# Vision tower with a two-of-sixteen expert layer: experts on every token against experts on gathered pages of tokens

## What was changed

The expert layer no longer runs on every token. The chunks form three groups (3, 3 and 2 chunks). For each chunk VectorE works out where each of a token's two copies goes in a list of 128-row pages, each page belonging to one expert; GpSimd scatters the rows to DRAM with eight indirect DMAs. When all of a group is scattered, its pages (40, 40 and 32, an upper bound that always suffices) are processed four at a time (a quad): loaded, transposed, multiplied by the w1 and w2 of the page's expert (its number is read into a register of TensorE), gated, transposed again, multiplied by w3 and stored to DRAM. At last GpSimd gathers the two rows of every token with eight indirect DMAs a chunk, and VectorE weighs and adds them. The DRAM pages are first filled with zeros by three DMAs (7.34 MB). The hardware loops are unrolled, and the matmuls with `spread` and `fold`, the sums on GpSimd and the dispatch arithmetic are gone. Loops and bookkeeping of semaphores are left out below.

```diff
+GROUPS = ((0, 1, 2), (3, 4, 5), (6, 7))
+QUADS_FROM = ((5, 40, 7), (8, 40, 7), (10, 40, 5))     # step, slot, slots between quads
+GATHER_AT = ((7, 40), (10, 40), (11, 40))
+QUAD_AT = dict(turn=0, copy=1, up=2, silu=4, gate=5, flip=6, take=7, down=8, hand=9, store=10)
-    dict(score=1, turn_xn1=7, qk=2, embed=2, turn_probs=3, project=4, turn_x2=5, logits=4, up=12))
+    dict(score=1, turn_xn1=7, qk=2, embed=2, turn_probs=3, project=4, turn_x2=5, logits=4))
...
+def pages_of(group):
+    return -(-(len(GROUPS[group]) * 1024 // PAGE + 15) // QUAD) * QUAD
...
 # SyncE
             sp.dma_start(w3s[:], w3.rearrange("e h o -> h e o")).then_inc(d_ffn, 16)
+            sp.wait_ge(c_route, 1)
+            for n in range(len(GROUPS)):
+                sp.dma_start(pages_x[n].rearrange("(p r) f -> p r f", p=128),
+                             zeros[:].unsqueeze(1).to_broadcast([128, pages_of(n), 2 * E])).then_inc(zeroed, 16)
...
+            def load_quad(n):
+                group, q, _ = QUADS[n]
+                if q == 0:
+                    for c in GROUPS[group]:
+                        sp.wait_ge(scattered[c], 16 * 2 * TILES)
+                wait(sp, page_turned, n - XB + 1)
+                rows = pages_x[group][QUAD * PAGE * q:QUAD * PAGE * (q + 1)]
+                sp.dma_start(page_in[:, n % XB], rows.rearrange("(j p) f -> p j f", p=PAGE)).then_inc(
+                    page_loaded[n % XB], 16)
...
 # GpSimd
-            def add_pair(c, q):
...
+            def scatter(c):                              # slot 13 of the step after chunk c's attention
+                pool.wait_ge(routed, c + 1)
+                if c == 0:
+                    pool.wait_ge(zeroed, 16 * len(GROUPS))
+                for k in range(2):
+                    for t in range(TILES):
+                        at = TILES * k + t
+                        pool.indirect_dma_start(
+                            out=pages_x[group_of(c)],
+                            out_offset=bass.IndirectOffsetOnAxis(ap=slots[:, c, at:at + 1], axis=0),
+                            in_=xn2_parts[:, c % 2, t].bitcast(F32), in_offset=None).then_inc(scattered[c], 16)
+
+            def gather(c):
+                wait(pool, weighted, c - 2)
+                for t in range(TILES):
+                    for k in range(2):
+                        at = TILES * k + t
+                        pool.indirect_dma_start(
+                            out=taken[:, c % 3, t, k], out_offset=None, in_=pages_y[group_of(c)],
+                            in_offset=bass.IndirectOffsetOnAxis(ap=slots[:, c, at:at + 1], axis=0),
+                        ).then_inc(gathered[c % 3], 16)
...
+                    for group, at in enumerate(GATHER_AT):
+                        if (i, s) == at:
+                            wait_pages_stored(pool, group)
+                            for c in GROUPS[group]:
+                                gather(c)
...
 # TensorE
-                pe.matmul(dst[:], w_hi[:, n, e], x2T[:, g], start=True, stop=False)
-                pe.matmul(dst[:], w_lo[:, n, e], x2T[:, g], start=False, stop=True).then_inc(made, 1)
...
+            def rank(c):                                 # slot 10: ranks of the tokens within each expert
+                pe.wait_ge(both_made, c + 1)
+                o = b_m[:, 0:X * (TILES + 1)]
+                pe.matmul(o, before_bf[:], both[:].rearrange("p t x -> p (t x)"), start=True, stop=False)
+                for t in range(TILES):
+                    ins = pe.matmul(o[:, X * (t + 1):], ones_bf[:],
+                                    both[:, t].unsqueeze(1).to_broadcast([128, TILES - t, X]),
+                                    start=False, stop=t == TILES - 1)
...
+            def up(n):
+                k = bank_set(n)
...
+                read_experts(n)                          # four numbers from SBUF into registers
+                pe.wait_ge(page_copied, n + 1)
...
+                for j in range(QUAD):
+                    dst, xT = b_h[k][:, 2 * HID * j:2 * HID * (j + 1)], pageT[:, n % 2, PAGE * j:PAGE * (j + 1)]
+                    e = bass.ds(experts[n][j], 1)
+                    pe.matmul(dst, xT, w_hi[:, e].rearrange("p a h -> p (a h)"), start=True, stop=False)
+                    ins = pe.matmul(dst, xT, w_lo[:, e].rearrange("p a h -> p (a h)"), start=False, stop=True)
...
+            def turn_hidden(n):                          # four transposes; turn_pages is the same on page_in
...
+            def down(n):
+                for j in range(QUAD):
+                    e = bass.ds(experts[n][j], 1)
+                    ins = pe.matmul(b_y[k][:, E * j:E * j + E], hiddenT[:, n % 2, PAGE * j:PAGE * j + PAGE],
+                                    w3s[:, e].rearrange("p a o -> p (a o)"), start=True, stop=True)
...
 # ScalarE: per quad copy_pages, silu_up, copy_hidden (128x512 each) in place of silu_up per expert, hold_weights
 # VectorE: per quad gate_hidden (128x512) and copy_y (128x256) in place of gate_hidden per expert, weigh_pair
+            def find_slots(c):                           # slot 11, between centre and copy_xn1
+                dve.wait_ge(ranked, c + 1)
...                                                      # 17 operations of 16 to 289 elements a partition,
+                    nc.vector.tensor_reduce(slots[:, c].rearrange("p (k t) -> p k t", k=2), picked[:], AX_X,
+                                            ALU.add).then_inc(routed, 1)
...
+            def combine(c):                              # one step after the gather
+                dve.wait_ge(gathered[c % 3], 16 * 2 * TILES * (c // 3 + 1))
+                nc.vector.tensor_tensor(taken_w[:], taken[:, c % 3],
+                                        top_w[:, c].unsqueeze(3).to_broadcast([128, TILES, 2, E]),
+                                        ALU.mult).then_inc(weighted, 1)
...
```

More of the change, by code:

```diff
@@ L52, with quads, quads_at, bank_set @@
     dict(turn_xn1=10, qk=2, v=2, patches=4, embed=2),
-    dict(score=1, turn_xn1=7, qk=2, embed=2, turn_probs=3, project=4, turn_x2=5, logits=4, up=12))
+    dict(score=1, turn_xn1=7, qk=2, embed=2, turn_probs=3, project=4, turn_x2=5, logits=4))
 EPS = 1e-5
 MASKED = -1e30
+def pages_of(group):
+    return -(-(len(GROUPS[group]) * 1024 // PAGE + 15) // QUAD) * QUAD
+def quads():
+    out = []
+    for group, (step, slot, every) in enumerate(QUADS_FROM):
+        for q in range(pages_of(group) // QUAD):
+            out.append((group, q, SLOTS * step + slot + every * q))
+    return out
+QUADS = quads()
+def quads_at(step, slot, stage):
+    return [n for n, (_, _, at) in enumerate(QUADS) if at + QUAD_AT[stage] == SLOTS * step + slot]
+def bank_set(n):
+    return n % 2 if QUADS[n][2] >= SLOTS * TAIL else 0
+def earlier_in_set(n):
+    for m in range(n - 1, -1, -1):
+        if bank_set(m) == bank_set(n):
+            return m
+    return None
+def last_quad(group):
+    return max(n for n, (g, _, _) in enumerate(QUADS) if g == group)
 def vit_tower(nc, x, tok_W, tok_b, pos_embed, w_qkv, b_qkv, w_proj, b_proj, gate_w, gate_b, w1, w2, w3, out):
@@ L140, in vit_tower @@
         top_inv = sb("top_inv", [128, TILES])
-        top_w = sb("top_w", [128, TILES, 2])
+        top_w = sb("top_w", [128, CHUNKS, TILES, 2])
         hot = sb("hot", [128, 2, TILES, X])
[L143 to L146, removed]
+        both = sb("both", [128, TILES + 1, X], BF16)
+        room = sb("room", [128, 2, X])
+        fill_at = sb("fill_at", [128, 2, X])
+        over = sb("over", [128, X])
+        over_steps = sb("over_steps", [128, X, 4])
+        page_line = sb("page_line", [128, 2 * X + 1])
+        page_sums = sb("page_sums", [128, X + 1, X + 1])
+        open_at = sb("open_at", [128, X])
+        shift = sb("shift", [128, X])
+        page_ends = sb("page_ends", [128, 3 * X])
+        moved = sb("moved", [128, X])
+        spill = sb("spill", [128, TILES, X])
+        slot_of = sb("slot_of", [128, TILES, X])
+        picked = sb("picked", [128, 2, TILES, X])
+        slots = sb("slots", [128, CHUNKS, 2 * TILES], I32)
+        ended = sb("ended", [64, 3 * X])
+        ended_sum = sb("ended_sum", [64, 1])
+        page_count = sb("page_count", [1, 64], I32)
+        page_expert = sb("page_expert", [1, 3, 64], I32)
         ln = [{"stats": sb(f"stats{n}", [128, TILES, 6]), "mv": sb(f"mv{n}", [128, TILES, 2]),
@@ L210, in wait, with wait_pages_stored @@
                 eng.wait_ge(s, n)
[L212 to L238, removed]
+        def wait_pages_stored(eng, group):
+            last = last_quad(group)
+            for k in range(YB):
+                eng.wait_ge(y_stored[k], 16 * len([n for n in range(last + 1) if n % YB == k]))
@@ L240, in vit_tower, with roles, group_ending, group_of @@
+        def roles(step):
+            return [c if 0 <= c < CHUNKS else None for c in (step, step - 1, step - 2, step - 3)]
+        def group_ending(c):
+            for n, chunks in enumerate(GROUPS):
+                if c == chunks[-1]:
```

(144 more changed lines are left out.)

630 lines of the change are left out of this document (284 added, 346 removed).

## The computation

```python
h = tok(x, W, b, pos_embed)                                  # (4, 1024, 64)
h = h + attn(layernorm(h), w_qkv, b_qkv, w_proj, b_proj)
# expert layer, on layernorm(h):
logits = einsum('bsd,de->bse', x, gate_w) + gate_b
top_probs, top_idx = top_k(softmax(logits), 2)
top_probs = top_probs / sum(top_probs)
dispatch = sum(one_hot(top_idx, 16) * top_probs[..., None], axis=-2)
h1 = einsum('bsd,edh->bseh', x, w1)                          # 64 -> 128, every expert
h2 = einsum('bsd,edh->bseh', x, w2)
expert_out = einsum('bseh,eho->bseo', silu(h1) * h2, w3)     # 128 -> 64
h = h + einsum('bseo,bse->bso', expert_out, dispatch)
```

## Baseline

| | |
|---|---|
| time, median of 3 | 420.66 us |
| span of the profiled execution | 421.2 us |
| TensorE matmul busy | 381.5 us (91%) |
| VectorE, ScalarE, GpSimd busy | 262.1, 204.3, 149.1 us |
| mean granted TensorE clock | 0.969 of full |
| first and last of the eight softmax exponentials start at | 40.3 and 351.5 us |
| idle matmuls in the first three steps | 21.4 us |
| moved by DMA | 6.70 MB |

### Its profile

How to read it: one execution, slowest core, us unless ns; L and a number is a source line. 1 busy time by engine, 2 the same in 40 slices (tenths; PEclk the granted TensorE clock), 3 DMA queues, 4 the chain that set the end, 5 groups by cost and what they waited for, 6 DMA issues and landing times.

```text
span 421.2 us, 8884 instructions
## 1 busy us (share of the span) xinstructions
PE 381.5 (91%) x3125; PEld 217.4 (52%) x3155; DVE 262.1 (62%) x662; ACT 204.3 (49%) x316; POOL 149.1 (35%) x193
## 2 busy tenths in 40 slices
PE   4899889999899989998699989999899999998994
PEld 2463654675357645764247644674456534644342
DVE  7317247467865787468465688468855686575552
ACT  3434434945286526653175544854384338443440
POOL 5206832125511371235302362135411550254232
PEclk9957999999999999999699999999999999999997
DMA  5910000000010000000010000000000000000000
GB/s 119 189 39 1 15 2 2 8 9 1 0 39 16 2 2 12 16 1 2 5 37 16 0 0 14 9 7 2 1 14 15 0 2 12 3 1 13 2 0 12
DMA packets 13168, 6.70 MB, mean 16 GB/s; under 512 B 7430, under 2 KB 12103, under 8 KB 13127
## 3 DMA queue, kind: packets, MB, share of 16 engines
q1 hardware_dynamic: 13044, 6.12, 7.4%
q10 hardware_dynamic: 82, 0.02, 0.0%
HBM read 4.03 MB, written 1.05 MB: 12 GB/s over the span
## 4 chain that ended last, share of the span: by engine, by line
PE 61%; DVE 12%; ACT 10%; issue 7%; another core or an unknown queue 5%; POOL 2%; DMA 1%; ACTq 1%; POOLq 0%; DVEq 0%
PE b_y L631 10%; PE b_h L622 6%; PE b_h L623 5%; PE b_h1a L622 5%; DVE hidden L1013 4%; PE b_s L539 4%; PE b_p L539 4%; PE b_h1a L623 3%; ACT silu L799 3%; PE b_h1b L622 3%; ACT by_frame L749 3%; PE b_m L652 2%; PE b_m L581 2%; PE b_h1b L623 2%
## 5 line engine op out<-in xcount | busy, mean ns | idle before, releaser
L1013 DVE TENSOR_TENSOR hidden<-silu,b_h 128x512 f32<-128x512 f32 x128 | 88.0, 688 | 82.4 <-ACT silu L799 38.1
L425 POOL TENSOR_TENSOR y_sum<-y_sum,y_w 128x512 f32<-128x512 f32 x48 | 61.5, 1281 | 105.3 <-DVE y_w L1022 104.9
L806 ACT COPY weight<-b_y 128x512 f32<-128x512 f32 x64 | 37.4, 584 | 109.5 <-remote 57.1
L631 PE MATMUL b_y<-hidden,w3s 128*64 128x512 f32 x256 | 69.0, 617 | 1.0 <-ACT weight L806 1.0
L622 PE MATMUL b_h<-x2T,w_hi 128*128 128x512 f32 x128 | 53.1, 415 | 11.6 <-DVE hidden L1013 10.7
L1022 DVE TENSOR_TENSOR y_w<-b_y,weight 128x512 f32<-128x512 f32 x64 | 43.9, 686 | 12.3 <-PE b_y L631 12.3
L623 PE MATMUL b_h<-x2T,w_lo 128*128 128x512 f32 x128 | 50.9, 397 | 0.0
L422 POOL TENSOR_TENSOR y_sum<-y_w 128x512 f32<-128x512 f32 x8 | 10.2, 1280 | 86.8 <-DVE y_w L1022 86.8
L622 PEld LDWEIGHTS b_h<-x2T,w_hi 128*128 128x128 f32 x128 | 24.1, 188 | 31.5 <-DVE hidden L1013 27.0
L799 ACT ACTIVATE silu<-b_h1b 128x512 f32<-128x512 f32 x64 | 38.5, 602 | 3.3 <-PE b_h1b L623 3.0
L799 ACT ACTIVATE silu<-b_h1a 128x512 f32<-128x512 f32 x64 | 38.5, 602 | 3.0 <-PE b_h1a L623 2.9
(11 more groups left out here) (119 smaller groups left out, 622.8 us busy)
## 6 DMA issues: line engine op xcount, KB each, us to landing
w<-in_L_ffn_w_dram SPq DMA_DIRECT2D x4, 512.0 KB, 8.8
x_stage<-in_x_dram SPq DMA_DIRECT2D x4, 256.0 KB, 2.6
k_diag<-kT SPq DMA_DIRECT2D x64, 16.0 KB
out_dram<-result SPq DMA_DIRECT2D x8, 128.0 KB, 2.0
w3s<-in_L_ffn_w_dram SPq DMA_DIRECT2D x1, 512.0 KB, 10.4
pos<-in_L_tok_pos_embed_dram SPq DMA_DIRECT2D x1, 256.0 KB
Wqkv<-in_L_attn_w_qkv_dram SPq DMA_DIRECT2D x1, 48.0 KB
gate<-in_L_ffn_gate_w_dram SPq DMA_DIRECT2D x2, 4.0 KB
```

The costliest lines, as they stand in the source:

```text
L425: pool.tensor_tensor(y_sum[:], y_sum[:], y_w[:, q % 2], ALU.add).then_inc(summed, 1)
L631: ins = pe.matmul(b_y[64 * k:64 * k + 64, :], w3s[:, 2 * q + k], hidden[:, (2 * q + k) % 4], start=True, stop=True)
L806: nc.scalar.copy(weight[:, q % 2], b_y[:]).then_inc(w_held, 1)
L1013: nc.vector.tensor_tensor(hidden[:, e % 4], silu[:, e % 2], b_h2[:], ALU.mult).then_inc(hid_done, 1)
```

## Expected

TensorE, mostly its 16 dense experts, bounds the kernel before; afterwards attention's serial chain sets the step. Terms 40 + 20 + 224 + 40 + 15 + 23 + 83 = 445 us; forecast 440 us, range 388 to 478.

## On the chip

Change in run time: +29.3%.

The changed kernel takes 546.32 us (median of 4 runs, 539.01 to 547.15) against 420.26 us before: 1.293 times as long, 95% interval 1.284 to 1.303. The ratio is formed from undisturbed runs alone, so it is a little under the quotient of the two medians. The profiled execution spans 545.4 us at a mean granted TensorE clock of 0.696, against 421.2 us at 0.969.

A forecast was written before the change was run, and what follows sets the result against it.

The forecast's parts named there:

- The start: Before exponential 0, at 40 us before: zeros queued ahead of the first key transfers take 37 us, 20 counted as delay.
- Steps without quads: Attention steps with no expert work: the serial chain sets a bare step of 30 us, taken as 32; seven make 224.
- Quads beside attention: Twenty quads falling into steps with attention: about 4 us each, half of it in gaps, 40 us.
- The first 24 gathers: On GpSimd ahead of an exponent VectorE needs: 24 us by its smallest operation, 1.01 us, of which 15 delay.
- The end: Rest of the last attention 23 us; behind it, with nothing overlapping, ranks, scatter, eight quads, 16 gathers and sum 83 us.

## Looking back

### Why the prediction was wrong

The direction was right, the size was not: 440 us was forecast (388 to 478) and 546.32 us measured. The main cause of the slowdown is that the quads (four pages of 128 tokens each) hardly run under attention: without the 20 quads that stand in the attention steps the kernel takes 454.98 us, so they cost 91 us, 4.6 us each. With all 28 quads put behind attention, where nothing can hide them, it takes 517.21 us, 29 us less than with 20 of them interleaved. About 30 us is what the first 24 gathers had cost by standing ahead of a small operation that VectorE needs, and in that order they no longer do. So interleaving bought nothing against running them alone, where they came 4.3 us apart at a granted clock of 0.90. Against that, taking 16 dense experts out of a step bought only 7.5 us of its 44.5.

Term by term, with what each was forecast at and what it measured:

- **The start.** 20 us of delay for the 7.34 MB of zeros ahead of the first key transfers; measured 17.5 us (first softmax exponential at 57.8 us in place of 40.3). With the zeros issued later it started at 38.7 us and the kernel took 528.96 us. The mechanism was right. That the size was close is partly luck: 20 was taken out of a transfer of 37 us without a working, and SyncE was through with issuing the zeros 21.9 us after the first (13.97 to 35.89 us).
- **Steps without quads.** The prediction took 32 us: a chain of 29.1 us in the trace before, less 3 of idle matmuls, 3 for the slot search, and some for the clock. Measured 37.0 and 37.1 us in the kernel without early quads. Only 1.5 us of that chain were idle matmuls (0.65 us at 42.93 and 0.86 at 60.19). The changed kernel's first step, with no slot search ahead and 0.94 of the clock, took 30.1 us; the next took 36.9. Of the 6.8 us between them the slot search took 4.0 (87.92 to 91.91 us), not 3. The chain read also ended at the logits, without VectorE's choice of the best two (2.7 us), but it began with 3.5 us of scores that later steps do under other work; these two about cancel. The rest, about 3 us a step, is put down to the clock: its rows show 0.69, between its levels of 1.2 and 2.4 GHz, and the two key and query matmuls took 2.08 us where they took 1.13 before. The Trainium skill ("TensorE: Matmul & The Clock Gate", section "What's actually happening") says that the default state is throttled and activity releases the throttle; the trace agrees, with 0.55 in the stretch where TensorE was busy for 29.5 of 69.3 us, and with 0.69 turned into 0.91 in the same window when idle matmuls were put into its waits. Seven steps came to 256 us without quads and without the gathers' stall, where 224 were forecast: 32 us missed.
- **Quads beside attention.** The step that failed most. Four us each were forecast, "half of it in gaps", 40 us for 20. One turn of a quad took 6.9 us in the chain, of which TensorE had 5.5 and the SiLU and the product, which the sum left out, 1.3; 4.6 us of each reached the end of the kernel: 91 us, 51 more than forecast. About 2 of the 5.5 us are clock, by an estimate from rows: the hidden rows' transposes, the up and the w3 matmuls took 4.6 us in this turn, at 0.52, and 2.7 in the last quads, at 1.00. That attention leaves TensorE idle for a third of a step is true; but these gaps are waits for a serial chain on in-order queues, and the quad is another serial chain over the same three engines. Each engine's program order makes one chain wait where the other waits. A third of the 6.9 us was hidden, not half of 4.
- **The first 24 gathers.** Forecast at 24 us, with 15 of delay, by the 1.01 us of another operation; that this was near the 0.95 us of a gather is luck, and the 0.30 us to the next were not in it. They took 30 us in all, and nearly all of it delayed: VectorE waited 28.9 us. With them put behind the small exponent the kernel took 528.24 us, so 18 us are theirs for good.
- **The end.** 23 us for the rest of the last attention and 83 behind it, 106 together; measured 109 us in the kernel without early quads (125.5 with them, the 16 us being quads that run over). Eight quads were forecast at 36 us and took about 35, from the first page transpose at 478.8 to the last outputs at 513.6; 16 gathers at 18 us and took 19 to their last issue and 2.4 to land. Right to within 3 us.

The misses: 32 + 51 + 15 + 3 us, less 2.5 of the start, on the 445 us of the sum give 543.5 us, against a profiled span of 545.4. They must add up, as they are cut from the profiles of two kernels, with and without the early quads; it is no check of their causes.

Two things were shown not to be the cause. The single set of PSUM banks: with it in the tail too, the quads there stayed 3.8 us apart. The order of the w3 matmuls and the next quad's up matmuls: turned round, the kernel took 551.44 us.

The clock is a part of the cause whose size stays open. With idle matmuls in TensorE's waits it rose from 0.70 to 0.82 over the span and the time stayed at 544.6 us, but 50 us of its chain of waits were idle matmuls, so this doesn't price the clock. TensorE has 41% of the chain in the changed kernel, 224 us; at the full clock it would be some 68 us shorter (an estimate by the mean clock of 0.70), and 112 at the very most, both less than the 126 us by which the kernel is slower. So the low clock alone is not enough. What would let the two chains overlap was not found, and other distances between the quads were not tried. That the alternation on in-order queues, and not the clock, sets most of the 5 to 11 us between the early quads is read from the chain of waits and not shown by a run of its own.

### What to carry to other kernels

An idle share of an engine need not be room for other work if that work waits on the same engines in the same order: count the hops of the added chain, take each at its full length and at the clock that the traces show beside such waits, and hide nothing until a trace shows a second piece of work under the first. Dense work that keeps TensorE busy hides chains that sparse work lays bare; before replacing it, read how long a step takes where it is absent, from one point of a step to the same point of the next. Scatter and gather with one indirect DMA for 128 rows occupied GpSimd's in-order queue for about 1.25 us each here: keep small operations that others wait for ahead of them.

### What the runs showed of the hardware

- An indirect DMA of 128 rows took GpSimd 0.98 us (scatter of 512-byte rows) and 0.95 us (gather of 256-byte rows), with 0.30 us to the next; its landing came 2.2 and 2.4 us after the issue. Twice the length of the row made hardly a difference between these two. The Trainium skill ("Perfetto Trace Analysis", section "DMA Instruction — SWDGE (GPSIMD)") says that the profiler's end of such an instruction is the end of writing descriptors, not of the transfer; the trace agrees, with 0.98 us of instruction and 2.2 us to landing.
- Matmuls whose moving operand (an expert's w1 and w2) lay at an address from a register followed each other every 0.21 us for 256 columns where the granted clock was 0.52 and every 0.12 us where it was 1.00, beside 0.23 us for 512 columns with fixed addresses before, at 1.00: the register cost nothing between them.
- Raising the granted clock by filling waits gave nothing back on a chain where the fillers themselves stood: 0.69 to 0.91 in a step, and 36.9 us became 39.2.
